# Second edge product of a graph network: four 128-row products, or eight 64-row products in two row halves

**Profiler page.** One profiled execution on the slowest core, in us unless ns is written; L12 is line 12 of the kernel. 1 busy time (PEld: TensorE's weight loads), 2 busy tenths in 40 slices (PEclk: granted clock), 3 DMA queues, 4 the chain that ended last, 5 costly groups with the idle time before them and its releaser, 6 DMA issues.

```text
span 2599.9 us, 62392 instructions
## 1 busy us (share of the span) xinstructions
PE 2065.3 (79%) x23497; PEld 1666.0 (64%) x23498; DVE 1835.4 (71%) x2922; ACT 1117.4 (43%) x1936; POOL 1434.9 (55%) x1403
## 2 busy tenths in 40 slices
PE   2566658985788477777776899969997899969995
PEld 0233347985788356566654788848886788848884
DVE  8666668766432678888887777757776777767776
ACT  3666641011101233333333566646664566646663
POOL 1777775005775045554553477727774477727774
PEclk9999998987898689999998999979998899989997
DMA  6111111000110123232222243414442243414441
GB/s 226 21 25 24 21 25 24 1 0 13 27 26 13 40 79 96 87 96 88 93 90 86 80 130 130 136 38 135 135 130 95 83 135 128 133 48 131 131 132 55
DMA packets 229815, 207.04 MB, mean 80 GB/s; under 512 B 135891, under 2 KB 144339, under 8 KB 228539
## 3 DMA queue, kind: packets, MB, share of 16 engines
q1 hardware_dynamic: 216251, 196.33, 25.3%
q0 software_dynamic: 13312, 7.27, 1.3%
HBM read 151.39 MB, written 52.13 MB: 78 GB/s over the span
## 4 chain that ended last, share of the span: by engine, by line
PE 59%; DVE 20%; ACT 10%; issue 7%; ACTq 2%; POOL 2%; DVEq 0%; DMA 0%; SPq 0%; POOLq 0%
PE e_ps L1220 14%; PE agg_ps L1017 12%; PE agg_ps L1236 10%; PE agg_ps L1255 10%; PE z_ps L1212 8%; ACT adj L914 7%; DVE adj L1844 2%; DVE adj L1834 2%; DVE adj L1816 2%; DVE adj L1823 2%; PE e_ps L1127 1%; PE z_ps L1275 1%; DVE outs L1627 1%; ACT adj L868 1%; POOL adj L699 1%
## 5 line engine op out<-in xcount | busy, mean ns | idle before, releaser
L699 POOL TENSOR_TENSOR adj<-adj 128x512 f32<-128x512 f32 x410 | 449.4, 1096 | 393.2 <-ACT adj L854 378.6
L704 POOL TENSOR_TENSOR adj<-adj 128x512 bf16<-128x512 f32 x410 | 446.4, 1089 | 303.5 <-ACT adj L860 303.5
L670 POOL DMA_INDIRECT slots<-staged,slot_at x416 | 452.3, 1087 | 184.7 <-issue 130.5
L1220 PE MATMUL e_ps<-adj 128*128 128x128 f32 x3280 | 465.5, 286 | 24.8 <-DVE adj L1823 24.7
L854 ACT ACTIVATE adj<-adj 128x512 bf16<-128x512 f32 x410 | 258.3, 630 | 471.2 <-DVE adj L1816 471.2
L1807 DVE TENSOR_TENSOR adj<-e_ps,adj 128x512 f32<-128x512 f32 x410 | 283.5, 692 | 244.8 <-PE e_ps L1220 242.9
L1220 PEld LDWEIGHTS e_ps<-adj 128*128 128x128 f32 x3280 | 406.5, 195 | 68.8 <-DVE adj L1823 68.8
L1255 PEld LDWEIGHTS agg_ps<-adj 128*128 128x128 fp8e4 x3280 | 276.3, 101 | 203.2 <-issue 188.7
L1823 DVE SCALAR_TENSOR_TENSOR adj<-adj 128x512 f32<-128x512 f32 x410 | 368.8, 900 | 36.3 <-ACT adj L847 36.1
L1017 PE MATMUL agg_ps<-parts,adj 128*128 128x194 bf16 (+1 forms) x3750 | 338.9, 253 | 67.0 <-ACT parts L945 67.0
L1255 PE MATMUL agg_ps<-adj 128*128 128x192 bf16 x3280 | 362.5, 254 | 26.8 <-POOL adj L704 26.8
(11 more groups left out here) (236 smaller groups left out, 1842.9 us busy)
## 6 DMA issues: line engine op xcount, KB each, us to landing
adj<-turned_attr SPq DMA_DIRECT2D x164, 256.0 KB, 3.0
adj<-hot_sources SPq DMA_DIRECT2D x164, 256.0 KB, 3.5
adj<-hot_targets_in SPq DMA_DIRECT2D x164, 256.0 KB, 2.7
slots<-cat SPq DMA_DIRECT2D x8, 1394.0 KB, 17.8
adj<-slots SPq DMA_DIRECT2D x41, 272.0 KB, 3.2
turned_attr<-adj SPq DMA_DIRECT2D x41, 256.0 KB, 3.4
hot_sources<-adj SPq DMA_DIRECT2D x41, 256.0 KB, 2.0
hot_targets_in<-adj SPq DMA_DIRECT2D x41, 256.0 KB, 2.0
```

The costliest lines, as they stand in the source:

```text
L670: nc.gpsimd.indirect_dma_start(out=slots, out_offset=bass.IndirectOffsetOnAxis(ap=slot_at[:, t:t + 1], axis=0), in_=staged[:, k % 2, j, :] ...
L699: nc.gpsimd.tensor_tensor(rest_u[:, u % 2, :, :], msg_u[:, u % 2, :, :], parts_u[:, u % 3, :, 0, :], ALU.subtract).then_inc(rest_done, 1)
L704: nc.gpsimd.tensor_tensor(parts_u[:, u % 3, :, 2, :], rest_u[:, u % 2, :, :], parts_u[:, u % 3, :, 1, :], ALU.subtract).then_inc(low_done, 1)
L1220: last = nc.tensor.matmul(e_ps[:, n % 2, j * P:(j + 1) * P], act_u[:, n % 2, j * P:(j + 1) * P], WE2[:, l, :, :], start=True, stop=True)
```

**Timings so far.**

| what | value |
|---|---|
| time, median of 3 runs | 2601.95 us (2601.78 to 2603.2) |
| the profiled execution: time, span | 2601.66 us, 2599.9 us |
| PE / PEld / DVE / ACT / POOL busy | 79% / 64% / 71% / 43% / 55% of the span |
| share of the second edge product (L1220) in the chain that ended last | 14% |
| PE matmuls of L1220 | x3280, 465.5 us busy, 286 ns each |
| PE weight loads of L1220 (128 rows) | x3280, 406.5 us busy, 195 ns each |
| DVE addition of the second bias (L1807) | x410, 283.5 us busy, 692 ns each |

**Computes.**

```python
h = _leaky(x @ W1[l] + b1[l]) @ W2[l] + b2[l]
e = _leaky(edge_attr @ We1[l] + be1[l]) @ We2[l] + be2[l]     # We1: 32x64, We2: 64x64
msg = h[src] * e * dot_scale[l]
agg = jax.ops.segment_sum(msg, dst, num_segments=n)
out = x + agg * res_w[l]
mu = jnp.mean(out, axis=-1, keepdims=True)
var = jnp.mean(jnp.square(out - mu), axis=-1, keepdims=True)
x = (out - mu) * jax.lax.rsqrt(var + LN_EPS) * ln_g[l] + ln_b[l]
```

**Patch.** Each of the four products of a step becomes two: rows 0 to 63 of `act_u` with the 64 x 64 block of `WE2` for the even slot, into bank 0 of `e_ps`, and rows 64 to 127 with the other block for the odd slot, into bank 1. A step now uses half of each of the two banks, where it used one whole bank in turn. So `edge_rows(n)` waits until `e_sum` of the step before it is done, where it waited for the step two before. `e_sum` reads the two banks alternately, 64 columns at a time.

```diff
                 def edge_rows(u):
                     n = l * STEPS + u
                     pe.wait_ge(act_done, n + 1)
-                    wait(pe, e_added, n - 1)
+                    wait(pe, e_added, n)
                     for j in range(QUAD):
-                        last = nc.tensor.matmul(e_ps[:, n % 2, j * P:(j + 1) * P], act_u[:, n % 2, j * P:(j + 1) * P],
-                                                WE2[:, l, :, :], start=True, stop=True)
+                        for h in range(2):
+                            half = slice(D * h, D * (h + 1))
+                            last = nc.tensor.matmul(e_ps[:, h, j * D:(j + 1) * D], act_u[half, n % 2, j * P:(j + 1) * P],
+                                                    WE2[half, l, h, :], start=True, stop=True)
                     last.then_inc(e_done, 1)
...
-                        V.tensor_tensor(e_u[:, n % 2, :, :], e_ps[:, n % 2, :].rearrange("p (k d) -> p k d", d=D),
-                                        bc(BE2[:, l, :], 1, UNIT), ALU.add).then_inc(e_added, 1)
+                        V.tensor_tensor(e_u[:, n % 2, :, :].rearrange("p (j h) d -> p j h d", h=2),
+                                        e_ps[:, :, 0:QUAD * D].rearrange("p h (j d) -> p j h d", d=D),
+                                        bc(bc(BE2[:, l, :], 1, 2), 1, QUAD), ALU.add).then_inc(e_added, 1)
```

**Predicted.** PE was taken to bound layers 1 to 4, DVE and PE in turn layer 0; 23 us over 328 steps and 0 to 3 us in layer 0 led to a forecast of 2622 us, range 2560 to 2655.

**After the run.** Slower: a run takes 2.4% more time than it did.

The changed kernel takes 2665.43 us (median of 4 runs, 2665.29 to 2667.86) against 2602.57 us on the same chip: the ratio is 1.0242, 95% interval 1.0224 to 1.0259, some 63 us slower. The profiled spans are 2663.6 and 2599.9 us, 63.7 us apart.

A forecast was written before the change was run, and what follows sets the result against it.

The forecast's parts named there:

- halving the stream gains only some 0.05 us: Edge product: eight weight loads 0.11 us apart stay the bound at 0.9 us; only the last stream shrinks, some 0.05 us.
- two row halves work at once: First edge product: four 64-row loads fit into the same 0.30 us as two 128-row ones.
- the new wait and the addition over two banks cost nothing: DVE does e_sum before the leaky function that the product awaits anyway; its addition should keep 0.69 us.
- the stretch of the product grows from 0.92 to between 1.0 and 1.05 us: Edge product on PE: with its first load no longer hidden, 1.0 to 1.05 us instead of 0.92 us.
- the term of 0.07 us a step: PE's longer edge-product stretch, averaged over 328 steps: about 0.07 us each, 23 us.
- half of the growth taken up there: In the step where PE idles 0.18 us for DVE's leaky function, half of the longer stretch is absorbed.
- the passage out: Scatter behind a 64-row product: first load to first matmul 1.06 us, against 0.97 us with 128 rows.
- 0 to 3 us: Layer 0, bound by DVE and PE in turn: some 0 to 3 us more.

**Why the prediction was wrong.**

**The main cause.** PE bounds layers 1 to 4, and each passage from products over 128 rows to products over a 64-row half, and back, costs it time. The change makes six such passages in two steps where there were two, and two steps took 6.32 us instead of 6.06 us: 40 us over 4 x 38 pairs of steps. With one passage in and one out fewer (the first edge products, also 64-row halves, moved directly ahead of a second one), two steps took 6.01 us and the kernel 2601.81 us, the time of the kernel before. Four passages are left there where there were two; the halved streams (0.05 us a product) and the 0.18 us in which PE had waited for DVE pay for the other two. What its 38 steady pairs of steps a layer gain on the kernel before, 7.3 us in all, meets the 6.9 us that the first four steps of the layers lose. With the four original products cut to 64 rows and nothing else changed, which leaves out half of the arithmetic, the kernel took 2676.27 us. The Trainium skill ("TensorEngine Tiling (Array Packing)", Key Properties) says that changing the tiling mode, not just the tile, drains TensorE. The loads that start only with the first matmul of the product, after 0.16 us of idle, and the 0.1 us at each side agree.

**That halving the stream gains only some 0.05 us, since weight loads set the length of the product: right.** With 128 rows and 64 streamed columns the eight loads still took 0.97 us, the stretch of the product 0.87 us instead of 0.92, and the kernel 2604.41 us. The Trainium skill ("TensorE: Matmul & The Clock Gate", the section on loading the stationary operand) says that a load's time goes by its columns and not by its rows; 193 ns a load with 64 rows and 195 ns with 128 agree as to the rows.

**That two row halves work at once: right.** Sixteen 64-row loads took the 0.97 us of eight 128-row ones.

**That the new wait and the addition over two banks cost nothing: right.** With the double buffer given back the kernel took 2668.93 us, against 2665.43 us without it; the addition took 690 ns against 692 ns.

**That the stretch of the product grows from 0.92 to between 1.0 and 1.05 us: right, 1.04 us.** But the sum took this for the whole price of the passage. The step that failed is the term of 0.07 us a step, 23 us in 328 steps: it measured 0.13 us a step. The passage into the 64-row form also lengthens the stretch ahead of it (scatter behind the first edge product 0.69, now 0.78 us). In the step in which PE had not waited, scatter and product together grew by 0.21 us. In the other they grew by 0.03 us, as they took up the 0.18 us for which PE had waited on DVE; the prediction had half of the growth taken up there. The gathers add the last 0.02 us. The sign of the missing part stood in the trace before the change: there the gather took 0.85 us ahead of the first edge product in 64-row halves and 0.76 us ahead of a 128-row scatter. Only the passage out had been priced from a comparison.

**Two terms that the sum put at nothing.** The update of a finished block of nodes on VectorE came to lie on a GpSimd subtraction 44 times and took 1.1 us, where none of the 100 had taken over 0.46 us before, with the edge addition waiting behind it: 12.8 us. With the block taken at the end of the step no update was slow, and the kernel took 2653.2 us. And the first four steps of the layers took 10.9 us longer, of which 2.1 us are the 0.26 us of each pair again; in the rest PE's clock was at 1.2 GHz longer (granted clock 0.64 instead of 0.88 in layer 1). Layer 0 took 1.4 us more, as foreseen (0 to 3 us).

**How the terms make the miss.** 23 us were foreseen, and 40, 13 and 11 us came. The steady 40 us alone would have ended near 2642 us, inside the range; the two terms left out took the time 10 us above it. The forecast of 2622 us was also a little under its own sum: 2602 us, 23 us and 0 to 3 us for layer 0 make 2625 to 2628 us.

**What stays open** is what holds the clock down. That the clock makes most of the 10.9 us can be read within one kernel. In the run with the first edge products moved directly ahead of a second one, the four layers do the same work; here are the first four steps of its layers 1, 3 and 4, in order of length (window: us, busy us and count of PE, PEld, DVE, ACT, POOL, then the granted clock, DMA share, GB/s):

```profile
2029.50:2041.20 11.70, 10.83 (x155) 8.23 (x156) 7.92 (x11) 4.91 (x9) 4.26 (x4) 0.88 0.09 25
1447.90:1462.20 14.30, 14.14 (x154) 11.12 (x155) 7.44 (x11) 4.89 (x8) 4.35 (x4) 0.61 0.07 19
2318.00:2333.70 15.70, 15.70 (x157) 12.51 (x156) 7.26 (x12) 5.56 (x9) 5.44 (x5) 0.53 0.06 19
```

The clock rose from 1.2 to 2.4 GHz 2.9, 11.0 and 14.8 us after these windows begin. In the kernel before it rose 2.9 to 4.4 us after the same point of the four layers, in the changed one 10.4 to 14.9 us after it. It isn't the 64-row form as such that holds it down: with the original products left at 128 rows and cut to 64 streamed columns it rose after 10.2 to 11.3 us, and the first steps took 9.5 us longer as well. No run changed the clock by itself.

**What to carry to other kernels.**

Where products over all rows and products over row halves alternate, count the passages and put products of one form side by side; here taking out one passage in and one out was worth 0.31 us of a 6.32 us pair of steps. Splitting a product into row halves gained next to nothing here, where the weight loads set its length (0.97 us for eight 128-row loads and for sixteen 64-row ones): look at the spacing of the loads, not at the columns streamed. And compare both neighbours of a form before pricing it, the stretch ahead as well as the one behind.

**What the runs showed of the hardware.**

Weight loads in float32 start 0.11 us apart, with 64 or 128 rows and 64 or 128 streamed columns, and those of two row halves run side by side. A 64-column update on VectorE that starts 0.06 us behind a GpSimd operation of 1.09 us takes 1.11 us instead of 0.29 (most updates of that kernel), so that 0.26 us more in a pair of steps on another engine can bring on stalls between two operations that nobody touched. A kernel can lose at the start of its layers what it gains in them: with 64 streamed columns 9 us were gained in the steady steps and 9.5 us lost at the start, where the granted clock was 0.63 instead of 0.88. The same four steps of the same kernel took from 11.7 us at a granted clock of 0.88 to 15.7 us at 0.53.
